# Turned sums and layer products in one PSUM bank, a fifth bank for edge logits, bias rows written three tiles ahead

**Profile.** One profiled execution on the slowest core, in us unless ns is written; L12 is line 12 of the kernel. 1 busy time (PEld: TensorE's weight loads), 2 busy tenths in 40 slices (PEclk: granted clock), 3 DMA queues, 4 the chain that ended last, 5 costly groups with the idle time before them and its releaser, 6 DMA issues. The chain is left out here.

```text
span 5576.0 us, 86962 instructions
## 1 busy us (share of the span) xinstructions
PE 4012.4 (72%) x18762; PEld 3066.0 (55%) x18763; DVE 3670.6 (66%) x11238; ACT 2032.7 (36%) x5477; POOL 3626.7 (65%) x3655
## 2 busy tenths in 40 slices
PE   5488888888888888888888736666666666666662
PEld 3366666666666666666666525555555555555551
DVE  8777777777777777777777545555555555555554
ACT  0243433434333343333433213333333333333334
POOL 0477666666666666666666337777777777777773
PEclk9799998999999999999999868888888888888886
DMA  1355555555555555555555434444444434444433
GB/s 42 105 154 152 140 144 147 140 149 139 143 148 141 146 141 143 146 143 147 139 143 146 78 108 106 106 106 106 106 107 106 106 106 106 106 106 106 106 106 65
DMA packets 544286, 679.76 MB, mean 122 GB/s; under 512 B 340246, under 2 KB 376430, under 8 KB 543996
## 3 DMA queue, kind: packets, MB, share of 16 engines
q0 software_dynamic: 174144, 469.02, 32.0%
q1 hardware_dynamic: 355132, 196.63, 13.2%
q10 hardware_dynamic: 14976, 13.69, 0.7%
HBM read 650.32 MB, written 27.79 MB: 122 GB/s over the span
## 5 line engine op out<-in xcount | busy, mean ns | idle before, releaser
L612 POOL DMA_INDIRECT rows<-in_x,picked x1785 | 1823.1, 1021 | 960.4 <-issue 543.7
L1468 POOL DMA_INDIRECT room<-nodetab,nbr_idx x1736 | 1642.8, 946 | 562.4 <-issue 487.6
L645 PE MATMUL bank<-w_edge,feats 128*128 128x258 f32 x3264 | 1067.9, 419 | 441.4 <-ACT bank L781 426.1
L660 PE MATMUL bank<-rows,hot 128*128 128x320 f32 x3570 | 1328.2, 474 | 9.4 <-DMA rows<-in_edge 6.4
L1498 PE MATMUL bank<-room,w 128*128 128x258 f32 x3472 | 1033.8, 461 | 55.6 <-ACT w L1544 54.9
L1530 ACT ACTIVATE w<-off,logit 128x128 f32<-128x128 bf16 x1736 | 534.0, 388 | 1359.6 <-DVE logit L1582 1359.6
L645 PEld LDWEIGHTS bank<-w_edge,feats 128*128 128x128 f32 x3264 | 608.2, 208 | 666.2 <-ACT bank L781 509.0
L1498 PEld LDWEIGHTS bank<-room,w 128*128 128x128 f32 x3472 | 798.6, 237 | 250.3 <-ACT w L1544 102.7
L1015 DVE SCALAR_TENSOR_TENSOR unused<-bank,a_relu 128x258 bf16<-128x258 f32 x1632 | 682.3, 420 | 316.8 <-PE bank L645 312.6
L1489 PE MATMUL bank<-ident,w 128*128 128x128 f32 x1736 | 298.7, 323 | 782.2 <-ACT w L1530 782.2
L660 PEld LDWEIGHTS bank<-rows,hot 128*128 128x128 f32 x3570 | 748.8, 210 | 187.4 <-issue 40.8
(11 more groups left out here) (314 smaller groups left out, 4484.4 us busy)
## 6 DMA issues: line engine op xcount, KB each, us to landing
feats<-in_edge SPq DMA_DIRECT2D x408, 256.0 KB
rows<-in_edge SPq DMA_DIRECT2D x255, 128.0 KB, 2.9
rows<-in_x,picked POOLq DMA_INDIRECT x1785, 3.0
room<-nodetab,nbr_idx POOLq DMA_INDIRECT x1736
rows<-in_edge SPq DMA_DIRECT2D x153, 160.0 KB, 3.3
nodetab<-tab ACTq DMA_DIRECT2D x52, 129.0 KB, 3.2
x_blk<-in_x SPq DMA_DIRECT2D x52, 128.0 KB, 2.1
x_rows<-u_n ACTq DMA_DIRECT2D x52, 128.0 KB
```

Source lines behind the costliest of these rows:

```text
L612: pool.indirect_dma_start(out=rows[:, STARTS[j] + s, 0:D], out_offset=None, in_=a["x"], in_offset=bass.IndirectOffsetOnAxis(ap=picked[j][: ...
L645: mm(y, feats[:, f0 * P:(f0 + 1) * P], w_edge[:], start=False, stop=True, skip_group_check=True).then_inc(o["y_ready"], 1)
L660: ins = mm(S_PS, hot[j % HR][:, s - STARTS[j], :], rows[:, s, :], start=(s == 0), stop=(s == SA - 1), skip_group_check=True)
L1468: pool.indirect_dma_start(out=nbr[:, u * GC + k, :], out_offset=None, in_=nodetab, in_offset=bass.IndirectOffsetOnAxis(ap=nbr_idx[u][:, k: ...
```

**Starting point.**

- median of three runs: 5577.67 us (5574.44 to 5582.21)
- profiled execution, span: 5576.0 us
- passes of the second stage: 51
- PE, DVE, POOL, ACT busy: 72%, 66%, 65%, 36%
- PE waits for a bias row, 450 to 3100 us: 386.7 us in 136 waits

**Reference program.**

```
x = layernorm(x + L0(x, edge_attr_64, src, dst))
x = layernorm(x + L1(x, edge_attr_128, (src, dst)))

L0: messages = concat(x[src], edge64) @ W_message
    agg = segment_sum(messages, dst)
    h = layernorm(relu(agg) + x);  h = MLP of 3 layers with residuals
    out = layernorm(x + h)
L1: h = lrelu(x @ W + b);  edge_h = lrelu(edge128 @ ew_W + ew_b)
    e = concat(h[tgt], h[nbr], edge_h) @ a_W + a_b      # tgt = src, nbr = dst
    alpha = softmax of e over the edges of one tgt
    out = lrelu(segment_sum(alpha * h[nbr], tgt))
```

**Change tried.** The turned sums now lie in bank 7, over `ND`; the turned h0 goes to `YT` in the same bank. The triangle counts lie in bank 4 over the columns of the packed sort. Bank 6 becomes a fifth logit bank. Since 32 tiles don't divide by five, the ring of banks runs 5, 4, 5, 4, 5, 4, 5: `SINCE[kk]` is how many tiles back the same bank was used. It is 5 for tiles 0 to 3, 5 to 8, 14 to 17 and 23 to 26, and for tile 4; it is 4 for tiles 9 to 12, 18 to 21 and 27 to 30, and 9 for tiles 13, 22 and 31. ACT writes the row of tile kk+3 in step kk. On PE the triangle moves ahead of the turned rows and the turned h0 in step 9 and waits for the first pack of the pass; the second half of the sort waits for the kept triangle; ACT's `keep_triangle` also waits for the turned rows. The pairwise wait of PE stays.

```diff
@@ -528,13 +528,21 @@
                 "x", "s", "sps", "st", "agg", "h0", "h0ps", "h0t", "y0", "y1", "y2", "act0", "act1", "act2",
                 "res0", "res1", "res2", "back", "x1", "x1ps", "x1t", "hid", "tab", "tab_out", "x1_out", "dve", "p", "var", "std")}
             block = ctx.enter_context(nc.Block())
-            TR, TRI = banks[6][:, 0:(KC + 1) * P], banks[6][:, (KC + 1) * P:(KC + 1) * P + NB * U]
-            ND, YT = banks[7][:, 0:D], banks[7][:, D:2 * D]
+            TR, ND, YT = banks[7][:, 0:(KC + 1) * P], banks[7][:, 0:D], banks[7][:, D:2 * D]
+            TRI = banks[4][:, 0:NB * U]
+            LOGITS = (banks[0], banks[1], banks[2], banks[3], banks[6])
+            RING = [b for many in (5, 4, 5, 4, 5, 4, 5) for b in range(many)]
+            assert len(RING) == TILES
+            SINCE = [next(n for n in range(1, TILES + 1) if RING[(kk - n) % TILES] == RING[kk]) for kk in range(TILES)]
+
+            def logits_of(kk):
+                return LOGITS[RING[kk % TILES]][:, 0:D + 2]
+
             SORT, TURNED, S_PS = banks[4][:, 0:3 * N2], banks[4][0:N2, 3 * N2:3 * N2 + P], banks[5][:, 0:W0]
             assert 3 * N2 + P <= 512
 
 
-            Y0, LOG0, SUM0 = 2 * EB, EB, NB_SUMS
+            Y0, LOG0, SUM0 = 2 * EB, max(n - kk for kk, n in enumerate(SINCE)), NB_SUMS
             STARTS = [sum(SUMS[:j]) for j in range(NB_SUMS)]
             BATCH = [j for j, n in enumerate(SUMS) for _ in range(n)]
             FIRST, LAST = 3, 30
@@ -640,7 +648,7 @@
                         pe.wait_ge(f_in[c % 2], p * (TILES // EB // 2 * 16) + (c // 2 + 1) * 16)
                     if kk % 2 == 0:
                         pe.wait_ge(o["seeded"], p * TILES + (kk + 2))
-                    y = banks[kk % EB][:, 0:D + 2]
+                    y = logits_of(kk)
                     f0 = kk % (2 * EB)
                     mm(y, feats[:, f0 * P:(f0 + 1) * P], w_edge[:], start=False, stop=True, skip_group_check=True
                        ).then_inc(o["y_ready"], 1)
@@ -665,19 +673,21 @@
                 def triangle(p):
 
                     pe.wait_ge(o["tot_ready"], p + 1)
-                    pe.wait_ge(o["tri_kept"], p)
+                    pe.wait_ge(o["packed"], p * U + 1)
                     for u in range(U):
                         for n in range(2):
                             ins = mm(TRI[:, u * NB:(u + 1) * NB], below_bf[:], fold[:, u::U, n], start=(n == 0), stop=(n == 1))
                     ins.then_inc(o["tri_ready"], 1)
 
-                def sort(w, u, tiles):
+                def sort(w, u, tiles, last=False):
 
                     if tiles[0] == 0:
                         if u == 0:
                             pe.wait_ge(o["slot_ready"], w * 4 + 4)
                             pe.wait_ge(o["tagged_ready"], w + 1)
                         pe.wait_ge(o["rows_ready"], w * U + (u + U))
+                        if u == 1 and not last:
+                            pe.wait_ge(o["tri_kept"], w + 1)
                     for t in tiles:
                         at = u * L + t
                         ins = mm(SORT, slot[:, at, :], tagged[:, at, :, :, :].rearrange("p n f b -> p (n f b)"), start=(t == 0),
@@ -722,7 +732,7 @@
 
                 def turn_h0(d):
                     pe.wait_ge(nx["h0"], d + 1)
-                    turn(TR, lambda c: u_n[:, c * P:(c + 1) * P], "h0ps")
+                    turn(YT, lambda c: u_n[:, c * P:(c + 1) * P], "h0ps")
 
                 def back(d):
                     pe.wait_ge(nx["res2"], d + 1)
@@ -748,21 +758,21 @@
                         for u, first in enumerate((4, 12)):
                             if first <= kk < first + 4:
                                 sort(p, u, tuple(range((kk - first) * 4, (kk - first) * 4 + 4)))
+                        if kk == 9:
+                            triangle(p)
                         if kk in (9, 17):
                             turn_rows(p, (9, 17).index(kk))
                         if kk in node:
                             node[kk](p)
-                        if kk == 9:
-                            triangle(p)
-
-                for b in range(EB):
-                    ins = mm(banks[b][:, 0:D + 2], ones[:], w_edge[:], start=True, stop=True)
+
+                for bank in LOGITS:
+                    ins = mm(bank[:, 0:D + 2], ones[:], w_edge[:], start=True, stop=True)
                 ins.then_inc(o["primed"], 1)
                 n = count_of(pe)
                 with pe.Fori(0, n) as p:
                     body(p)
                 for u in range(U):
-                    sort(n, u, tuple(range(L)))
+                    sort(n, u, tuple(range(L)), last=True)
                     turn_rows(n, u)
                 for kk in sorted(node):
                     node[kk](n)
@@ -773,12 +783,12 @@
                 act.wait_ge(consts, 1)
                 s = nc.scalar
 
-                AHEAD = 2
+                AHEAD = 3
 
                 def seed(p, kk):
 
-                    act.wait_ge(o["logit_ready"], p * TILES + (kk - EB + 1 + LOG0))
-                    s.copy(banks[kk % EB][:, 0:D + 2], b_edge[:]).then_inc(o["seeded"], 1)
+                    act.wait_ge(o["logit_ready"], p * TILES + (kk - SINCE[kk % TILES] + 1 + LOG0))
+                    s.copy(logits_of(kk), b_edge[:]).then_inc(o["seeded"], 1)
 
                 def narrow(p):
 
@@ -790,6 +800,7 @@
 
                 def keep_triangle(p):
                     act.wait_ge(o["tri_ready"], p + 1)
+                    act.wait_ge(o["turned"], p * U + 1)
                     for u in range(U):
                         ins = s.copy(hf[:, u::U, 0], TRI[:, u * NB:(u + 1) * NB])
                     ins.then_inc(o["tri_kept"], 1)
@@ -810,7 +821,7 @@
 
                 def take_h0(d):
                     act.wait_ge(nx["h0ps"], d + 1)
-                    s.copy(h_t[:].rearrange("p c n -> p (c n)"), TR[:, 0:KC * P]).then_inc(nx["h0t"], 1)
+                    s.copy(h_t[:].rearrange("p c n -> p (c n)"), YT).then_inc(nx["h0t"], 1)
 
                 def layer(n):
                     def fn(d):
@@ -1012,7 +1023,7 @@
 
                 def edge(p, kk):
                     dve.wait_ge(o["y_ready"], p * TILES + (kk + 1 + Y0))
-                    v.scalar_tensor_tensor(unused[:, kk % EB, :], banks[kk % EB][:, 0:D + 2], 0.0, a_relu[:], ALU.max, ALU.mult,
+                    v.scalar_tensor_tensor(unused[:, kk % EB, :], logits_of(kk), 0.0, a_relu[:], ALU.max, ALU.mult,
                                            accum_out=r_cur[:, kk:kk + 1]).then_inc(o["logit_ready"], 1)
 
                 def pick(p, j, tile):
```

**After the run.** Faster: a run takes 2.3% less time than it did.

The changed kernel takes 5450.15 us (median of four runs, 5444.4 to 5453.32), the kernel before on the same chip 5578.91 us: a ratio of 0.9768, 95% interval 0.9756 to 0.978, so 128.8 us less. The forecast was 5429 us with its own range 5405 to 5455. In what follows, A, B and C are the prediction's stops, the root is ACT's square root of a variance, "B to C" is the time from the start of tile 26 to the start of tile 2 of the next pass, and PEld is PE's weight load.

What follows compares the result with a forecast made beforehand. PE, busy 72% of the span, was taken as bound also by three stops a pass for ACT's bias rows. Direct 87 us plus clock 62 us gave 149 us off 5577.67: 5429 us, own range 5405 to 5455, overall 5398 to 5500.

Steps and rivals of the forecast that it cites:

- Stop A: PE's idle before tile 8, waiting for bias rows behind ACT's narrowing copies; predicted to vanish, 1.26 us won a pass.
- Stop B: PE's 3.42 us stop before tile 26, behind DVE's long norm; one copy fewer, 0.18 us won a pass.
- Stop C: PE's 3.90 us stop before tile 2 of the next pass, behind ACT's table load; 0.30 us won.
- Cover of "packed": Triangle's new wait before tile 10: PE predicted to arrive 0.20 us after the pack, so no cost.
- ACT's younger logits: Twelve distance-4 tiles wait for the logit of kk-1; cost taken as 0, up to 0.6 us per layer.
- Direct sum: Gains at the three stops added: 1.74 us a pass, 87 us over 50 passes.
- The clock: Shorter pass shifts against the low-clock stretches, shortening the one around tile 26: 1.23 us a pass, 62 us more.
- short form: Pass with 3.42 us of low clock around tile 26, 56.80 us long; forecast counted it after the change.
- long form: Pass with 6.84 us of low clock around tile 26, 58.03 us long; predicted not to hold.
- Rival 1: The clock's long form stays, so only the direct 87 us are won: 5491 us; chance 0.20.
- rival 2: Low-clock stretches shrink further, some 23 us net beyond the forecast: 5406 us; chance 0.12.

Runs made afterwards that it cites:

- e11: Kernel before, with ACT's narrowing copies at step 7 instead of 6, so tile 9's row is written right after the root: 5471.05 us, 0.9802.
- e4: Changed kernel, but PE waits for each tile's row instead of a pair's, with a logits' scratch slot for each bank: 5413.07 us, 0.97.
- e8: Kernel before on its four banks, with rows three tiles ahead and PE's wait for each tile's row: 5449.94 us, 0.9763.
- e5: Changed kernel with rows four tiles ahead, ring 4, 4, 4, 5, 5, 5, 5, a scratch slot for each bank, pairwise wait kept: 5629.02 us, 1.0074.
- e7: e5 with PE waiting for each tile's row instead of a pair's: 5746.8 us, 1.0297.

**Why the prediction was right, and where it was off.**

**Stop A, 1.26 us predicted: right place, 1.42 us.** From the second message product to tile 8 it was 1037.06 - 1031.39 = 5.67 us, now 1058.39 - 1054.14 = 4.25 us. The idle figure of a wait counts from a modelled end of the sort's products (0.68 us); the next product in fact starts 0.52 us after them. I had read 0.16 us too little from the idle figure. Of this, 0.04 us is given back between tiles 8 and 10, by the wait for "packed". That A is a cause, and by far the largest, is shown by e11.

**Stop B, 0.18 us: 0.17 us.** Root to tile 26 was 1008.51 - 1007.59 = 0.92 us and is 1087.71 - 1086.96 = 0.75 us. That the pair holds the stop at tile 26 is shown by e4, where it moves to tile 27 and loses 1 us.

**Stop C, 0.30 us: won and lost.** 2.03 to 1.73 us, then 0.31 us more up to the sort of step 4 (0.22 on average). I had named DVE's tagging as what could bring this term to 0, and taken the upper bound. The term is 0 to 0.1 us.

**Cover of "packed": not quite; of ACT's younger logits: held.** I gave the first 0.20 us. Of that, 0.16 us was the misread idle time, and two tiles no longer slowed by a stop bring PE another 0.1 us earlier: the wait binds by some 0.1 us. The 12 rows at distance 4 cost nothing in the changed kernel: tile 10 to tile 22 takes 18.48 us and took 18.51. e8 and e5 show where such rows do cost.

**Direct sum:** 1.42 + 0.17 - 0.01 = 1.58 us a pass, not 1.74; over 48 passes 76 us, not 87. Passes of one form check it: a long one went from 58.03 to 56.36 us, a short one from 56.80 to 55.17 us, so 1.6 to 1.7 us. That the terms come so near to their forecast is in part luck: A was taken too low by about as much as C was too high.

**The clock, 62 us: right mechanism, mis-sized.** I counted the short form for every pass. It came in 38 of 49 (in one of these the clock didn't fall at B at all). The long form fell from 45/47 to 11/49 of the passes, 0.73 of them, and the forms differ by 14.64 - 13.28 = 1.36 us: 1.0 us a pass, 48 us. 76 + 48 = 124 us against 124.5 measured in the profiled pair; forecast were 149 us, where the medians give 128.8. Rival 1 (the long form stays) missed by 41 us, rival 2 (still shorter) by 44. The last stage stays as it was, as said. The relation between the clock's fall and PE's restart did drift: 976.12 and 1198.18 start passes of 56.3 us, the passes between them take 55.1 to 55.3. That is what the Trainium skill's page "TensorE: Matmul & The Clock Gate", section "What's actually happening", makes one expect with its free-running monitor; the trace agrees, and does not prove the inside.

**What to carry to other kernels.**

Look at what an in-order engine has written ahead at the moment it starts to wait, and at how many rows the consumer asks for at once: a third row ahead cured the one stop where it completed a pair, and left the other two. Ask which edit of order gives the same: moving two copies behind one bias row (e11) gave 109 of the 129 us without a bank, and a finer wait (e4) gave 37 us more than the change itself. More ahead isn't better: with each further row the reuse wait reaches a younger result, and the row stands in the queue before the work that makes others late (e5, e7).

**What I had not expected of the hardware.**

Removing a stop changed the clock elsewhere in the pass, and that gave about two thirds as much again as the stops themselves (48 beside 76 us). In the kernel before one relation of clock and pass, at 58.03 us, repeated through the stage; a pass 1.6 us shorter fell out of it. And adding 28 or 58 products that compute nothing made the changed kernel 39 to 40 us faster, while 40 more on top of the finer wait gave under 2 us (5413.07 to 5411.44 us): there the low clock no longer held the stretch from B to C. What a low stretch costs depends on its place, 1.0 to 1.3 us around B and 0.2 us after C, for 3.4 us of it each.
